# State space: the upsampled tile is made in TensorE's step 13 of the preceding tile instead of 14

**Profiler page.** How to read it: one execution, slowest core, us unless ns; L and a number is a source line. 1 busy time by engine, 2 the same in 40 slices (tenths; PEclk the granted TensorE clock), 3 DMA queues, 4 the chain that set the end, 5 groups by cost and what they waited for, 6 DMA issues and landing times.

```text
span 12587.3 us, 161054 instructions
## 1 busy us (share of the span) xinstructions
PE 11479.8 (91%) x33595; PEld 4292.2 (34%) x33771; DVE 9913.6 (79%) x12698; ACT 7890.3 (63%) x12822; POOL 7875.4 (63%) x5926
## 2 busy tenths in 40 slices
PE   4989898989999998999999999999999999999998
PEld 1333333333333333333333333333333333333333
DVE  6454545454645444999999999999999999999999
ACT  1333333333333334888888888888888888888887
POOL 6030303030303002999999999999999999999999
PEclk9989898989999999999999999999999999999999
DMA  2010101010000001444444444444444444444444
GB/s 58 2 28 2 29 2 28 2 29 9 21 9 21 2 2 73 177 173 183 168 183 172 178 179 171 183 168 182 176 174 180 170 183 171 179 177 174 183 167 183
DMA packets 408439, 1433.35 MB, mean 114 GB/s; under 512 B 180242, under 2 KB 180370, under 8 KB 267926
## 3 DMA queue, kind: packets, MB, share of 16 engines
q1 hardware_dynamic: 408342, 1432.48, 30.6%
HBM read 1380.68 MB, written 51.62 MB: 114 GB/s over the span
## 4 chain that ended last, share of the span: by engine, by line
PE 16%; DVE 16%; issue 14%; ACT 12%; POOL 2%; DVEq 1%; ACTq 0%; POOLq 0%; DMA 0%; SPq 0%
DVE bbank L940 7%; PE ybank L1195 6%; DVE h L961 6%; ACT da L1085 4%; PE ubank L1137 2%; POOL e L837 2%; PE bbank L1185 2%; ACT L1018 2%; PE vbank L1144 2%; PE vbank L1143 2%; DVE qn L930 1%; PE ubank L1147 1%; ACT so L1053 1%; DVE dl L919 1%; ACT ed L1037 1%
## 5 line engine op out<-in xcount | busy, mean ns | idle before, releaser
L871 POOL TENSOR_TENSOR pr<-h,cc 128x512 f32<-128x512 f32 x4110 | 5170.0, 1272 | 647.8 <-DVE h L961 587.8
L961 DVE TENSOR_TENSOR_SCAN h<-da,h,bbank 128x512 f32<-128x512 f32 x3597 | 4506.4, 1264 | 0.0
L1195 PE MATMUL ybank<-pr,m_small 128*128 128x512 f32 x8214 | 4191.9, 602 | 0.3 <-POOL pr L871 0.3
L433 ACT ACTIVATE prob<-st 128x512 f32<-128x512 f32 x2048 | 1223.2, 597 | 2575.3 <-PE st L565 2575.3
L1085 ACT ACTIVATE da<-dl,a 128x512 f32<-128x512 f32 x3600 | 2445.1, 713 | 103.8 <-DVE dl L919 94.2
L940 DVE TENSOR_TENSOR bbank<-bbank,du 128x512 f32<-128x512 f32 x3598 | 2425.9, 674 | 60.5 <-PE bbank L1185 58.3
L308 DVE TENSOR_REDUCE mpart<-s 128x1 f32<-128x512 f32 x2048 | 1322.5, 686 | 1090.5 <-PE s L531 1082.4
L565 PE MATMUL st<-qf,kf 65*128 (+1 forms) x4096 | 2121.7, 620 | 5.9 <-ACT qf L437 5.9
L241 POOL TENSOR_TENSOR rowsum<-xin 128x1024 f32<-128x1024 f32 x64 | 153.9, 2405 | 2997.8 <-PE vb L598 2907.7
L1185 PE MATMUL bbank<-bcs,selb 96*128 96x512 bf16 x3599 | 1394.3, 388 | 545.1 <-DVE h L961 544.4
L1195 PEld LDWEIGHTS ybank<-pr,m_small 128*128 128x128 f32 x8214 | 1561.9, 194 | 907.7 <-issue 619.7
(11 more groups left out here) (156 smaller groups left out, 12444.9 us busy)
## 6 DMA issues: line engine op xcount, KB each, us to landing
cc<-c_rows SPq DMA_DIRECT2D x1032, 1024.0 KB, 7.7
cc<-c_rows SPq DMA_DIRECT2D x258, 512.0 KB, 11.5
upw<-up SPq DMA_DIRECT2D x260, 256.0 KB, 10.3
xin<-x SPq DMA_DIRECT2D x128, 512.0 KB, 6.8
out<-ot SPq DMA_DIRECT2D x256, 128.0 KB, 2.3
zw<-zn_tokens SPq DMA_DIRECT2D x780, 32.0 KB, 10.5
c_rows<-crows SPq DMA_DIRECT2D x258, 36.0 KB
zn_tokens<-znb SPq DMA_DIRECT2D x64, 128.0 KB, 2.0
```

The source lines that it names most:

```text
L433: act.activation(prob[t % 4][:, :], st[t % 2][:, :], ACT.Exp).then_inc(exp_done, 1)
L871: pool.tensor_tensor(pr[:, n % 8, :], h[:, n, :], cc[par][:, n, :], ALU.mult).then_inc(prod_done, 1)
L961: dve.tensor_tensor_scan(h[:, n, :], decay, inp, h[:, n, TB - 1:TB], ALU.mult, ALU.add).then_inc(scan_done, 1)
L1195: pe.matmul(ybank[:, :], w("ident"), pr[:, n % 8, :], start=False, stop=(n == S - 1))\
```

**Starting point.**

| | us |
|---|---|
| median of 3 runs | 12582.6 (12581.31 to 12587.69) |
| the profiled execution | 12589.15 |
| its span, first to last instruction | 12587.3 |
| busy in it: TensorE, VectorE, ScalarE, GpSimd | 11479.8, 9913.6, 7890.3, 7875.4 |
| mean granted clock of TensorE | 0.970 |

**Computes.**

```python
xz = u @ in_proj_w.T;  xh, z = xz[:, :128], xz[:, 128:]
xc = silu(causal convolution of xh with 4 taps)
dbc = xc @ x_proj_w.T            # dt (4), B (16), C (16)
delta = softplus(dt @ dt_proj_w.T + dt_proj_b);  A = -exp(A_log)
h = h * exp(delta * A) + (delta * xc) * B     # 128 x 16 states, one position after the other
y = ((h @ C) + xc * D) * silu(z)
p = silu(layernorm(y @ out_proj_w.T @ proj_w.T + proj_b))
out = p + x
```

**Patch.** K goes from 14 to 13, and TensorE's upsampling goes from prep -2 to prep -3. So the loop body of TensorE, VectorE, ScalarE and GpSimd begins at step 13, and the twelve matmuls stand behind `add_state(10)` of step 13 instead of `add_state(11)` of step 14. ScalarE's copies stay at prep -1, that is in step 15. On VectorE, step 13 is now written in the part of the body that leaves out the wait for the product of the tile before. SyncE's program stays.

```diff
--- before.py
+++ after.py
@@ -618,7 +618,7 @@
                 project(b * NQ + NQ - 1)
 
 
-K = 14
+K = 13
 LEAD = 4
 AHEAD = 3
 LAG = 3
@@ -1093,11 +1093,11 @@
                 else:
                     decay(n + LEAD - S, g + 1, 1 - par, False)
 
-            for n in range(-2, K):
+            for n in range(-3, K):
                 prep(n, 0, 0, None, True, True)
             for n in range(LEAD):
                 decay(n, 0, 0, True)
-            for n in (-2, -1):
+            for n in (-3, -2, -1):
                 prep(n, 1, 1, 1, False, True)
             for n in range(K):
                 step(n, 0, 0, True)
@@ -1127,7 +1127,7 @@
             pe.wait_ge(ini_v, 14)
 
             def prep(n, tau, par, count, start=False):
-                if n == -2:
+                if n == -3:
                     pe.wait_ge(zw_in[par], count * 64)
                     pe.wait_ge(bcs_done, tau)
                     pe.wait_ge(ct_done, tau)
```

**Forecast.** VectorE was taken to set the pace in the state space, losing time to waits for ScalarE's decay and TensorE's late bank. Terms 87 + 29 + 1 = 117 us off 12582.6 gave 12466 us, range 12404 to 12500.

**Effect.** Run time went down by 0.93%.

| | median us | range | runs |
|---|---|---|---|
| before | 12583.9 | 12581.31 to 12587.69 | 4 |
| after | 12466.76 | 12465.53 to 12471.52 | 4 |

The ratio is 0.9907 (95% interval 0.9890 to 0.9925): 117 us less, where 117 were forecast. The profiled execution after took 12465.74 us with a span of 12463.9.

A forecast was written before the change was run, and what follows sets the result against it.

The forecast's parts named there:

- (1): TensorE's twelve upsampling matmuls behind step 13's sum fill the wait for scan 13 at no cost, 0.15 us to spare.
- (2): TensorE's slow-clock stretches near tile boundaries, costing 4.77 us per 14 tiles, all go: 87 us (bounds 0 and 87).
- (3): Late tile's convolution starts 0.23 us sooner, cutting VectorE's wait before scan 10 from 0.66: 29 us (0 to 84).
- (4): The loop's seam, the jump back one step earlier, costs 0; without any cover on VectorE 68 us.
- (5): At the end, the extra tile runs 13 steps instead of 14, sparing GpSimd's last product: about 1 us.
- Clock alone: Rival: slow stretches go, but something else on TensorE keeps the convolution as late: 12494 us, chance 0.08.
- Convolution alone: Rival: convolution comes sooner, but TensorE's slow stretches stay, fed by the remaining gaps: 12553 us, chance 0.06.
- nothing moves: Rival: TensorE's queue reaches the twelve matmuls only when scan 13 ends: 12582 us, chance 0.05.
- The slow clock spreads: Rival: the new 0.7 us gap on TensorE brings a slow stretch in every late tile: 12669 us, chance 0.04.
- The table load slips forward: Rival: ScalarE's table load precedes the convolution wait in late tiles too, 86 in place of 29: 12408 us, chance 0.07.

The follow-up runs named there:

- e6: Kernel of e5 with GpSimd's product du one step earlier (prep 11 instead of 12): 12387.30 us, 0.9834 of before.
- e1: Kernel before, twelve matmuls still in step 14, with extra unused matmuls of about 0.9 us in step 13: 12504.45 us, 0.9923 of before.
- e2: Kernel after with the twelve upsampling matmuls put back into step 14, so only the loop's seam moved: 12607.85 us, 1.0004 of before.
- e7: Kernel before with two of ScalarE's waits ahead of the SiLU moved up to prep -1, as in e5: 12504.60 us, 0.9928 of before.
- e8: Kernel after with the twelve upsampling matmuls one step earlier still, in step 12: 12469.54 us, 0.9900 of before.
- e3: Kernel after with extra unused matmuls of 0.9 us in step 14, where the twelve stood before: 12487.86 us, 0.9910 of before.
- e4: Kernel after with ScalarE's three waits ahead of the SiLU reordered, the one for the convolution last: 12513.95 us, 0.9930 of before.
- e5: Kernel after with ScalarE's waits for a sum and du moved to prep -1, so the SiLU waits for the convolution alone: 12424.35 us, 0.9864 of before.

**Why the prediction was right.**

**What bounds it.** VectorE sets the pace: e6, where its last waits go, has it busy all the time. The two waits of the earlier trace rows, with the overlap that they break, were the whole of what could be gained but for du's one or two tenths of a microsecond a tile. That the total came out to the microsecond, 117 against 117, is in part luck: before took 12583.9 us in this comparison, but 12594 and 12603 beside the experiments, where the same change would have read some 127 to 136 us (an estimate: less the 12466.76 of after). The terms below do not depend on that.

**(1) The twelve matmuls.** As forecast: 0.95 us behind the sum, 1.09 us long, 0.15 us to spare. They wait for nothing there.

**(2) The clock, 87 us.** All stretches are gone. e1 measured the term by itself, 86 us by the tile lengths. In the profiled executions, from the first scan 0 to the last scan of a step 12, the state space takes 7639.8 us before, 7552.6 in e1 and 7521.9 after: 87 us for the clock and 31 for the convolution. e2 and e7 showed what does not bring the clock's part about. The new gap that was put at 0.7 us measures 0.52 in the early and, by the same view, 0.64 in the late tile; no slow stretch follows it. That the two waits have to stand side by side was argued from the kernel before and is borne out by after and e8, which leave one of them each. The Trainium skill (TensorE: Matmul & The Clock Gate, section Seeing it yourself) warns that clock events in a trace have been seen unreliable. The runs here give no sign of that: where the rows had the clock at half, matmul starts and VectorE's waits agreed with them, and in e1 both went together.

**(3) The convolution, 29 us.** The wait fell from 0.66 to 0.44 (0.43 forecast), the late tile from 29.74 to 29.51. Between e1, which has the clock's gain alone, and after, the late tile differs by 29.76 - 29.51 = 0.25 us, 32 us in 128 tiles. The step by which it was forecast held too: the matmul of the bank of step 3 starts 0.01 us behind its weights in place of 0.23. e3 showed that it is TensorE's work in step 14 that passes on.

**(4) and (5)** The seam is nothing, by e2. From the last scan of a step 12 to the end of the span it takes 10.2 us before and 9.0 after, where 1 us was forecast. GpSimd's order at the end is du, then the residual, without the product of the earlier trace rows between them:

```profile
12458.47 1.25 POOL L841 TENSOR_TENSOR du<-dl,xc 128x512 f32<-128x512 f32 x1
12459.68 1.25 POOL L853 TENSOR_TENSOR ot<-so,ures 64x512 f32<-64x512 f32 x1
```

**The rivals.** *Clock alone* is what e1 built, and after is faster by the convolution. *Convolution alone* and *nothing moves* fall with the missing waits for TensorE's bank. *The slow clock spreads* falls with the clock of 1.00. *The table load slips forward* did not happen, 128 late loads remain, but the reason that I gave for its place was only half right: e4 took away the register instruction's part and the load stayed late. What counts is which instruction carries the wait for the convolution. Made to happen by e5, it brought most of what the rival had priced: 29.51 to 29.17 us in the late tile, and 12424 us where 12408 were given; du is the rest.

**What to carry to other kernels.**

Where an engine that is not the bound shows two waits side by side ahead of a late chain, moving independent work into either of them can pay twice, once through TensorE's clock and once through the chain that it stood in. Here both waits gave the same, and the work cost nothing at its new place. Look for such a place by the starts of the same instruction over many tiles, since a loss that comes three times in 14 tiles hides in every mean. A move of this kind can be priced before it is made, by the weights' row (when the engine was allowed to start) beside the matmul's row (when it did). In this kernel it paid to let an activation that needs a table load wait for its input alone, with its other waits moved to an earlier instruction: otherwise the load ended up behind the input.

**What was not expected.**

Reordering the three waits of one activation cost 47 us: the first one written stayed on the activation and the others went to an instruction ahead of the table load, so that the load waited 3.57 us with it in every tile. And a delay of a tenth or two of a microsecond left no row among the waits: du, one product too late, cost VectorE 0.12 to 0.19 us a tile in e5 (29.10 and 29.17 against 28.98) with a single wait for it on the list, and was seen only in the tile's length and by moving it (12424 to 12387 us on the same chip).
